# Experts in 47 blocks of 128 slots instead of 31 of 256, and layer 1's projection within its attention

### What does this kernel compute?

```python
def _L1_attn_ref(hidden_states, w_attn, b_attn, la_attn, lb_attn, w_proj, b_proj, la_proj, lb_proj, kv_scale, kv_zero_point):
    ...
    def lora_linear(x, w, b, la, lb):
        return x @ w + b + LORA_SCALE * (x @ la @ lb)
    ...
    attn = jax.nn.softmax(scores, axis=-1)
    out = jnp.einsum('bhqk,bhkd->bhqd', attn, v)
    out = out.transpose(0, 2, 1, 3).reshape(Bn, Tn, C)
    return lora_linear(out, w_proj, b_proj, la_proj, lb_proj)

def _L1_ffn_ref(x, Wg, We_gate, We_up, We_down, Ws_gate, Ws_up, Ws_down, Wsg):
    DIM = 1024; MOE_HID = 512; SHARED_HID = 2048; N_EXPERTS = 16; TOP_K = 2
    ...
    gates = jax.nn.softmax(xt @ Wg.T, axis=-1)
    scores, inds = jax.lax.top_k(gates, TOP_K)
    ...
    g = jnp.einsum('td,ehd->teh', xt, We_gate)
    u = jnp.einsum('td,ehd->teh', xt, We_up)
    h = jax.nn.silu(g) * u
    y_all = jnp.einsum('teh,edh->ted', h, We_down)
    ...
    shared = jax.nn.silu(xt @ Ws_gate.T) * (xt @ Ws_up.T) @ Ws_down.T
    y = y + jax.nn.sigmoid(xt @ Wsg.T) * shared
```

### What was edited?

Three things change. A block of the experts has 128 slots instead of 256, so there are 47; the rows are now the stationary operand and the weights the moving one, 512 columns wide, so the hidden values come out by row and are turned by four transposes before the down product, which runs one block behind. Gate and up weights are not fetched again when the block two before had the same expert. The shared pieces A and B are cut in quarters and spread evenly among the blocks, the last A piece included; the tail keeps four B pieces. In layer 1's attention the LoRA term and the projection of the first 12 of 16 token tiles are issued within the last 128 units, in parts of four or five matmuls, with their sums and statistics on VectorE; four tiles, the normalizing, the turning and the gate stay behind. The gate's weights are loaded earlier, to another place.

```diff
...
-SB = 256
+SB = 128
 NB = 2 * T // SB + NE - 1
...
+        LORA_AT, PART_AT, T1P_AT, HALF_AT, STAT_AT, RQ_AT, NMQ_AT = {}, {}, {}, {}, {}, {}, {}
+        u3_ = UNITS.index((NT - 1, 0, 0))
+        for w_ in range(NT - 1):
+            LORA_AT[u3_ + 2 + 2 * w_] = w_
+            T1P_AT[u3_ + 3 + 2 * w_] = w_
+        for n_ in range(48):
+            i_ = u3_ + 9 + int(n_ * 2.35)
+            t_, p_ = n_ // 4, n_ % 4
+            PART_AT[i_] = (t_, p_)
+            if p_ % 2:
+                HALF_AT[i_ + 1] = (t_, p_ // 2)
+            if p_ == 3:
+                STAT_AT[i_ + 2] = t_
+                if t_ % 4 == 3:
+                    RQ_AT[i_ + 3] = t_ // 4
+                    NMQ_AT[i_ + 4] = t_ // 4
...
+                if l and i in LORA_AT:
+                    pe_lora_p(E, LORA_AT[i], 6 + LORA_AT[i] % 2)
+                if l and i in PART_AT:
+                    pe_proj_part(E, *PART_AT[i], 6)
...
+                if l:
+                    if i in T1P_AT:
+                        dve_t1p(E, T1P_AT[i], 6 + T1P_AT[i] % 2)
+                    if i in PART_AT and PART_AT[i][1] == 0:
+                        dve_scaled1(E, PART_AT[i][0])
+                    if i in HALF_AT:
+                        dve_proj_half(E, *HALF_AT[i], 6)
+                    if i in STAT_AT:
+                        E.wait_ge(pj_e.sem, pj_e.at(1, STAT_AT[i], "x", 1))
+                        dve_stats(E, "p1", STAT_AT[i], XR(STAT_AT[i]))
+                    if i in NMQ_AT:
+                        dve_shift4(E, NMQ_AT[i])
...
-            att_last(E, 1)
-            E.dma_start(out=WG[:, :].rearrange("p (c e) -> p c e", c=NC),
+            E.wait_ge(qn_pe.sem, qn_pe.at(1, NT - 1, NC - 1))
+            E.dma_start(out=WG[:, 0:NC * (NE + 1)].rearrange("p (c e) -> p c e", c=NC),
                         in_=dram["wg"].rearrange("(c p) e -> p c e", p=128)).then_inc(w_gate.sem, w_gate.tick("g", 16))
...
+        def pe_lora_p(E, w, b):
+            bank_free(E, b)
+            E.wait_ge(w_lp.sem, w_lp.at("p"))
+            E.wait_ge(at_n.sem, at_n.at(1, w, NC - 1, "o"))
...
+        def pe_proj_part(E, i, part, b):
+
+            h = part // 2
+            if part == 0:
+                E.wait_ge(w_p.sem, w_p.at(1))
+            if part % 2 == 0:
+                bank_free(E, b + h)
+            for c in range((part % 2) * 4, (part % 2) * 4 + 4):
+                E.matmul(PS[b + h][:, :], XBC(c)[:, i * 128:(i + 1) * 128],
+                         WBP[:, c * D + h * TQ:c * D + (h + 1) * TQ], start=c == 0, stop=False)
+            if part % 2:
+                E.wait_ge(lo_v.sem, lo_v.at("p", i // 4))
+                E.matmul(PS[b + h][:, :], T1P[:, i * 128:(i + 1) * 128], WS2L[:, h * TQ:(h + 1) * TQ],
+                         start=False, stop=True).then_inc(pj_pe.sem, pj_pe.tick((1, i, h)))
+                bank[b + h] = (pj_e, (1, i, "x", h))
+
         def pe_proj1(E):
-            E.wait_ge(at_n.sem, at_n.at(1, NT - 1, NC - 1, "o"))
-            E.wait_ge(w_lp.sem, w_lp.at("p"))
...
             E.wait_ge(w_gate.sem, w_gate.at("g"))
...
+            for k in range(NTT + 2):
+                if k == 2:
+                    pe_lora_p(E, 3, 5)
+                for at, i in ((2, 12), (3, 13), (5, 14), (7, 15)):
+                    if k == at:
+                        for part in range(4):
+                            pe_proj_part(E, i, part, (i % 2) * 2)
+                if k < NTT:
                     pe_turn(E, "p1", k, xn(k), 6 + k % 2)
-                k = i - 4
-                if 0 <= k < NTT:
-                    pe_gate(E, k)
-                if i in (NTT + 1, NTT + 2):
-                    pe_hidden_shared(E, ("A", 0, 0), i - NTT - 1, i - NTT)
+                    if k % 2:
+                        bank[7] = (ln_2, ("p1", k))
+                if k >= 2:
+                    pe_gate(E, k - 2)
+                if k in (NTT - 1, NTT):
+                    pe_hidden_shared(E, ("A", 0, 0), k - NTT + 1, k - NTT + 2)
...
         def act_proj1(E):
...
+            for k in range(NTT + 1):
+
+                if k == 0:
+                    E.wait_ge(at_o.sem, at_o.at(1, len(UNITS) - 1))
+                if k == 4:
+                    E.wait_ge(at_n.sem, at_n.at(1, NT - 1, NC - 1, "o"))
+                if k == 7:
+                    E.wait_ge(pj_pe.sem, pj_pe.at(1, NTT - 1, 1))
+                if k == 8:
+                    E.wait_ge(pj_b.sem, pj_b.at("scaled", NTT - 1))
+                if k == 10:
+                    act_rstd4(E, 3)
+                if k < NTT:
+                    if k % 4 == 0:
+                        E.wait_ge(ln_v.sem, ln_v.at("p1", "nmq", k // 4))
+                    E.activation(xn(k), XR(k), AF.Identity, scale=lm("p1", k, 2), bias=lm("p1", k, 3)).then_inc(
+                        ln_a.sem, ln_a.tick(("p1", "nb", k)))
+                if k >= 2 and k % 2 == 0:
+                    act_take(E, "p1", k - 2, 6)
+
...
+        def dve_proj_half(E, i, h, b):
+            E.wait_ge(pj_pe.sem, pj_pe.at(1, i, h))
+            E.wait_ge(pj_b.sem, pj_b.at("scaled", i))
+            x = XR(i)[:, h * TQ:(h + 1) * TQ]
+            E.tensor_tensor(x, PS[b + h][:, :], x, ALU.add).then_inc(pj_e.sem, pj_e.tick((1, i, "x", h)))
...
+            E.memset(RK[:, 128:130], 0.0).then_inc(r_v.sem, r_v.tick())
+            E.tensor_tensor(RK[:, 130:128 + NB], RK[:, 2:NB], RK[:, 0:NB - 2], ALU.is_equal).then_inc(r_v.sem, r_v.tick())
             step()
+            E.scalar_tensor_tensor(RK[:, 128:128 + NB], RK[:, 128:128 + NB], float(NE * 128), RK[:, 0:NB], ALU.mult,
+                                   ALU.add).then_inc(r_v.sem, r_v.tick())
...
+            E.tensor_scalar(EBI[:, 0:NB], RK[:, 128:128 + NB], col("iota_p"), None, ALU.add).then_inc(r_v.sem, r_v.tick())
...
         def schedule():
...
+            out = [(("A", 0, q), 0, 4) for q in range(5)]
+            rest = [("A", 0, q) for q in range(5, 8)] + [("B", 0, q) for q in range(4)] + [("A", 1, q) for q in range(8)]
+            done = 0
+            for j in range(NB):
+                out.append((("blk", j, 0), 0, 4))
+                end = min(4 * len(rest), 4 * len(rest) * (j + 1) // (NB - 1))
+                while done < end:
+                    lo = done % 4
+                    hi = min(4, lo + end - done)
+                    out.append((rest[done // 4], lo, hi))
+                    done += hi - lo
+            return out + [(("B", 1, q), 0, 4) for q in range(4)]
...
+            elif s == ("B", 1, 0):
+
+                E.wait_ge(h_u.sem, h_u.at("blk", NB - 2, 0))
+            elif s == ("B", 1, 1):
+                E.wait_ge(ex_d.sem, ex_d.at(NB - 1, 1))
...
-                E.wait_ge(h_u.sem, h_u.at("blk", j - 2, 3))
+                E.wait_ge(h_u.sem, h_u.at("blk", j - 2, 0))
...
-                E.wait_ge(ex_d.sem, ex_d.at(j - 1, 3))
+                E.wait_ge(ex_d.sem, ex_d.at(j - 1, 1))
...
         def pe_turn_rows(E, j):
             E.wait_ge(xs_l[j % 2].sem, xs_l[j % 2].at(j))
-            for t in range(2):
...
+            bank_free(E, 6)
+            for c in range(NC):
+                i = E.transpose(ps_bf(6)[:, c * 128:(c + 1) * 128], XSL[j % 2][:, c * 128:(c + 1) * 128], CEYEB[:, :])
+            i.then_inc(ex_t.sem, ex_t.tick(j))
+            bank[6] = (ex_ta, (j,))
+
+        def act_take_rows(E, j):
+            E.wait_ge(ex_t.sem, ex_t.at(j))
+            E.activation(XTS[:, (j % 2) * D:(j % 2 + 1) * D], ps_bf(6), AF.Copy).then_inc(ex_ta.sem, ex_ta.tick(j))
+
+        def pe_hidden(E, j):
+            key = ("blk", j, 0)
+            b = (HX[key] % 2) * 2
+            E.wait_ge(ex_ta.sem, ex_ta.at(j))
+            E.wait_ge(w_gu[j % 2].sem, w_gu[j % 2].at(j))
+            for k in range(2):
+                bank_free(E, b + k)
                 for c in range(NC):
...
-                i.then_inc(ex_t.sem, ex_t.tick((j, t)))
...
+                    o = ((j % 2) * 2 + k) * WS + c * TQ
+                    i = E.matmul(PS[b + k][:, :], XTS[:, (j % 2) * D + c * 128:(j % 2) * D + (c + 1) * 128], WGU[:, o:o + TQ],
+                                 start=c == 0, stop=c == NC - 1)
+                if k == 0:
+                    i.then_inc(h_g.sem, h_g.tick(key))
+                else:
+                    i.then_inc(h_u.sem, h_u.tick(key))
+            bank[b], bank[b + 1] = (h_a, key), (h_v, key)
...
+        def pe_turn_hidden(E, j):
+            E.wait_ge(h_v.sem, h_v.at("blk", j, 0))
+            bank_free(E, 7)
+            for hc in range(4):
+                o = (j % 2) * TQ + hc * 128
+                i = E.transpose(ps_bf(7)[:, hc * 128:(hc + 1) * 128], HB[:, o:o + 128], CEYEB[:, :])
+            i.then_inc(ex_h.sem, ex_h.tick(j))
+            bank[7] = (ex_hv, (j,))
...
         def pe_out(E, j):
+            E.wait_ge(ex_hv.sem, ex_hv.at(j))
             E.wait_ge(w_d.sem, w_d.at(j))
...
+            for dh in range(2):
+                bank_free(E, 4 + dh)
...
+                    o = (j % 2) * TQ + hc * 128
```

(189 more changed lines are left out.)

158 lines of the change are left out of this document (44 added, 114 removed).

### Where does the old version spend its time?

The page is one execution under the profiler, slowest core; times in us unless marked ns, Lnnn a source line. Parts: engine busy times, 40 slices in busy tenths (PEclk is TensorE's granted clock), DMA queues, the critical chain, the costliest instruction groups (busy, mean ns, idle before and its releaser), DMA issues.

```text
span 2833.3 us, 43973 instructions; the slowest of 8 cores (2792.8 to 2833.3 us)
## 1 busy us (share of the span) xinstructions
PE 2460.1 (87%) x15108; PEld 1142.6 (40%) x15108; DVE 1305.3 (46%) x1956; ACT 1394.9 (49%) x2076; POOL 229.5 (8%) x226
## 2 busy tenths in 40 slices
PE   4988999996689999989988898868579999899985
PEld 2433322222334444433332232223236577565654
DVE  3547544326779159434467543327312222222248
ACT  4644778993478048225535688954422211222213
POOL 0000000006000000000000000000311000100132
PEclk9998999998899999989998999989789999999998
DMA  7089988944024574571787501020237766766366
GB/s 166 31 136 171 190 133 130 111 47 93 1 44 76 82 134 75 79 145 29 104 149 112 82 1 31 1 85 1 108 139 258 250 205 230 252 242 208 109 225 236
DMA packets 122723, 347.39 MB, mean 123 GB/s; under 512 B 13552, under 2 KB 62448, under 8 KB 112272
## 3 DMA queue, kind: packets, MB, share of 16 engines
q0 software_dynamic: 63488, 208.40, 38.4%
q1 hardware_dynamic: 57696, 134.94, 15.7%
q10 hardware_dynamic: 1328, 1.26, 0.1%
HBM read 412.42 MB, written 136.84 MB: 194 GB/s over the span
## 4 chain that ended last, share of the span: by engine, by line
PE 69%; DVE 8%; DMA 7%; ACT 7%; issue 6%; another core or an unknown queue 2%; POOL 1%; DVEq 0%; ACTq 0%; POOLq 0%; SPq 0%
PE ps L1312 8%; PE ps L1291 8%; PE ps L1791 7%; PE ps L978 5%; PE ps L1001 5%; PE ps L1918 5%; PE ps L934 4%; PE ps L1944 4%; PE ps L631 4%; DMA WD<-we_d_bf,EBI 4%; ACT PT L1061 4%; PE ps L651 4%; PE ps L1008 3%; PE ps L1831 2%; PE ps L984 2%
## 5 line engine op out<-in xcount | busy, mean ns | idle before, releaser
L1056 ACT ACTIVATE PT<-ps,BIASC 128x512 bf16<-128x512 f32 (+3 forms) x640 | 346.3, 636 | 86.7 <-PE ps L988 47.1
L1061 ACT ACTIVATE PT<-ps,BIAP,KVC 128x1024 bf16<-128x1024 f32 (+1 forms) x320 | 321.8, 1087 | 82.3 <-PE ps L988 51.0
L1805 ACT ACTIVATE SG<-ps 128x256 bf16<-128x256 f32 (+1 forms) x188 | 85.8, 457 | 429.4 <-PE ps L1918 227.9
L978 PE MATMUL ps<-QW,ARK 64*128 64x512 bf16 (+3 forms) x1280 | 234.9, 360 | 66.1 <-ACT PT L1061 43.5
L1001 PE MATMUL ps<-PT,ARV 128*64 128x512 bf16 (+3 forms) x1280 | 244.7, 377 | 13.9 <-DVE OC L1148 8.4
L1008 PE MATMUL ps<-PT,CONES 128*64 128x512 bf16 (+3 forms) x1280 | 230.9, 356 | 4.6
L1291 PE MATMUL ps<-XB,WBF 128*128 128x512 bf16 x1024 | 224.4, 382 | 2.7 <-DVE FR L1365 2.7
L1918 PE MATMUL ps<-XTS,WGU 128*128 128x256 bf16 x1984 | 221.7, 273 | 1.2 <-DVE XTS L1905 1.2
L1312 PE MATMUL ps<-WBF,HID 128*128 128x512 bf16 x1024 | 221.3, 379 | 0.0
L1152 DVE RECIPROCAL LC<-LC 128x512 f32<-128x512 f32 x64 | 214.5, 3352 | 6.6
L1918 PEld LDWEIGHTS ps<-XTS,WGU 128*128 128x128 bf16 x1984 | 194.0, 98 | 29.3 <-issue 1.3
(11 more groups left out here) (259 smaller groups left out, 3491.4 us busy)
## 6 DMA issues: line engine op xcount, KB each, us to landing
we_gu_bf<-we_gu POOLq DMA_DIRECT2D x16, 2048.0 KB, 22.2
WBF<-w_ff POOLq DMA_DIRECT2D x32, 1024.0 KB, 8.8
we_d_bf<-we_d POOLq DMA_DIRECT2D x16, 1024.0 KB, 11.3
x_by_slot<-ZERO SPq DMA_DIRECT2D x2, 7936.0 KB, 165.8
SWa<-ws_gu_bf SPq DMA_DIRECT2D x13, 1024.0 KB, 6.1
WBKV<-w_qkv POOLq DMA_DIRECT2D x4, 2048.0 KB, 24.8
ws_gu_bf<-ws_gu POOLq DMA_DIRECT2D x1, 8192.0 KB, 78.0
XSLa<-x_by_slot SPq DMA_DIRECT2D x16, 512.0 KB
```

The lines of the kernel that those rows point to most:

```text
L978: s = E.matmul(PS[b0 + hi][:, f:TQ], ARK[r, pr * T + kt * 128:pr * T + (kt + 1) * 128], qtile(qw, pr)[r, f:TQ], start=True, stop=not is0 a ...
L1056: E.activation(pt(i, hi)[:, f:TQ], PS[b0 + hi][:, f:TQ], AF.Exp, scale=0.125, bias=BIASC[:, k:k + 1]).then_inc(at_e.sem, at_e.tick((l, i)))
L1061: E.activation(both(i)[:, :, f:TQ], PSALL[:, b0 * TQ:(b0 + 2) * TQ].rearrange("p (h q) -> p h q", h=2)[:, :, f:TQ], AF.Exp, scale=KVC[:, 4 ...
```

### What were the times without the change?

| | |
|---|---|
| time, median of 3 runs | 2850.34 us (2833.97 to 2949.24) |
| profiled execution | 2835.08 us, span of its slowest core 2833.3 us |
| TensorE busy | 2460.1 us, 87% |
| ScalarE / VectorE / GpSimd busy | 1394.9 / 1305.3 / 229.5 us |
| chain that ended last | TensorE 69%, VectorE 8%, DMA 7%, ScalarE 7%, issue 6% |
| moved by DMA | 347.39 MB, mean 123 GB/s |

### What happened to the run time?

Change in run time: -0.73%.

The changed kernel takes 2821.79 us in the median of 20 runs, the kernel before 2834.9 us in the same runs; the ratio of the runs that are compared is 0.9927 (95% interval 0.9907 to 0.9947), a gain of about 20 us where 119 us were forecast. Runs in which one die showed a clearly lower clock are left out of the ratio. The profiled execution took 2807.92 us.

The account below looks back on a forecast made before the run. The prediction took TensorE to bound the kernel where the change acts. From 2834 us it took 64 for the projection and 57 for the blocks, about 2713, and predicted 2715 us, range 2665 to 2785.

Parts of the forecast that it names:

- The blocks' work on TensorE: Experts' blocks: 31 of 11.6 us (361 us) become 47 of 5.9 us (277 us), 84 us less.
- What that work was to be worth: Experts' blocks: a net gain of 55 to 60 us, entered in the sum as 57.
- 30 us for new waits: Blocks: experts' weights want near 300 GB/s against 253, so 30 us taken back as new waits for weights.
- Attention: Layer 1's attention: grows by about 20 us from the projection's matmuls issued within it.
- 52 us of the projection's matmuls: Within attention: TensorE gets some 240 more matmuls of 0.218 us, 52 us.
- a slack of TensorE: Within attention: TensorE's real slack is about a quarter of the 137 us.
- The stage behind attention: Last attention matmul to rank matmul: of 137 us about 84 go, an estimated 50 to 55 stay.
- the projection's move: Attention and the stage behind it together: a net gain of 64 us.
- The tail: End of the kernel: nearly unchanged, since VectorE's sums bound it.

Follow-up runs that it names:

- Halves: The changed kernel with the shared pieces put between the blocks in halves instead of quarters; 2795.2 us, measured once.
- whole pieces: The changed kernel with the shared pieces uncut, one behind about every third block; 2807.69 us, ratio to the kernel before 0.9875.
- the blocks alone: The kernel before with only the experts' part (128 slots, moving weights, quarters), projection, LoRA and gate weights as before; 2842.59 us, ratio 0.9991.

### Why was the prediction wrong?

**The blocks' work on TensorE fell as forecast.** Cutting the experts' 31 blocks of 256 slots into 47 of 128 was to save 84 us of matmuls. By the starts in the timelines a block of 256 took 11.6 us, 31 of them 361 us; one of 128 takes 5.85 us, 47 of them 275 us. That is 86 us less.

**What that work was to be worth was lost to waits for weights; this is the main cause of the outcome, and the step that failed.** The forecast took back 30 us for new waits, estimated from a mean rate of the DMA engines near 300 GB/s. The mean stayed lower than that (197 GB/s in the block stage, 207 before, on core 5) and the waits still grew by twice as much: TensorE stood idle 95.5 us of the stage in place of 38.5. It waited 76.4 us for shared weights, where before it had waited for none of them among the blocks, and 17.3 for the experts' weights, against 35.5 before. What counted was when each buffer comes free. The shared expert's work is cut in pieces, each with a load of weights, and among the blocks these loads have one buffer. Before, two blocks, 23 us, lay between two pieces. With each piece cut in quarters and these spread evenly, a load may start only when the last quarter has run, and the next quarter stands right behind it or one block (5.85 us) later. With the experts' gathers left out the longest wait for such a load on core 5 was 6.1 us; among them it was 15.4.

Two smaller terms close the sum. The last hidden piece of the shared expert moved from the tail into the blocks and took 14 us there, which the forecast put at nothing; the tail shrank by 5. And TensorE's matmuls ran slower behind the long waits (16 of them 6.52 us instead of 3.62; granted clock of the stage 0.93 against 0.98 before, between its levels of 1.2 and 2.4 GHz): with 86 us gone from the blocks and 14 added, its busy time fell by 58, which by difference leaves some 14 us to this. So the stage stayed at 605 us: 86 less, and 57, 14 and 14 more.

That the waits are the cause is shown by taking loads away. With the experts' gathers left out the stage took 518 us and the kernel 0.9612 of the time before (0.9586 to 0.9639); with the shared reloads left out 524 us and 0.9621 (0.9568 to 0.9675). The experts' part put in alone left the time at 0.9991 (0.9946 to 1.0035).

**It isn't only the cut into quarters.** Shared pieces put whole between the blocks end nearly all waits for shared weights, but then the experts' weights are waited for, 71 us on core 5, and the kernel took 0.9875 (0.9746 to 1.0005). Blocks of half the length give the 1 MB and 2 MB loads of a new expert half the time to hide behind, with the same buffers. Halves gave the fewest waits for weights (55 us on core 5) and 2795.2 us, timed once. A second buffer for the shared or the down weights wasn't tried, so it stays open how much of the 80 us it would return.

**Attention grew by 53 us, not 20.** The forecast moved 52 us of the projection's matmuls into the last 128 units of the attention (a unit is one key tile for a pair of heads) and let a slack of TensorE, a quarter of their 137 us, take most of them. Both terms were off. The 48 parts, of four or five matmuls, cost 0.97 or 1.29 us each by the starts, 54 us, and three LoRA steps about 5 more: 59. And the slack was less than half of what was counted on: before, TensorE was busy 114.50 of 130 us there, and waited 15 us for exponentials in the whole stretch; after, it still waits 9.7. A single unit misleads here: its exponential takes 1.087 us and TensorE's three pairs of matmuls 0.88, a fifth less, but TensorE waited at only 73 of the 128 units. 59 less the 5 us of waiting that went away is about the 53 measured; the lower clock of the stretch (0.97, before 1.00) lies within what this leaves uncertain, a few us. TensorE became what bounds the stretch: busy 174.18 of 184 us, ScalarE 134.95.

**The stage behind attention shrank nearly as forecast.** From the last pair of heads to the matmul that starts ranking the tokens by expert it went from 131 to 58 us, where 50 to 55 were forecast. Together with attention the projection's move is worth 20 us in the trace (that matmul at 1990.7 instead of 2010.5 us on core 5, 16 to 29 us earlier on the eight cores), not the 64 that were forecast, and the measured ratios, 0.9927 with it and 0.9991 without, say about the same.

**The tail was rightly called nearly unchanged**: 114.7 to 109.5 us, though a piece of 14 us left it.

### What carries over to other kernels?

When work is cut finer or made shorter, list for each buffer when it comes free and when its next contents are needed, and compare that gap with the load's time among the other transfers; a mean rate well below the peak (197 against 344 GB/s here) did not keep TensorE from waiting. Blocks of half the size halve the gap of every buffer that is filled once per block or per piece, so more buffers or another load order may have to come with them; here only other cuts of the shared pieces were tried. An engine's slack in a pipelined stretch is what it stands idle over the whole of it (15 us here), not a share read off one unit (27 us) or guessed (34); each instruction that is put there costs its full spacing once the slack is used up, and part of the slack stays unused.

### What did the runs show that was not expected?

In every kernel timed here one die loses 20 to 40 us between the rank matmul and the first block, while GpSimd scatters the rows: its four cores take 94 to 113 us for this stretch, those of the other die 71 to 78. In the traces of the kernel before (core 3: 2014.0 to 2120.0) and of the two kernels without some loads it was the first die; in those of the changed kernel, of whole pieces, halves and the blocks alone the second. By the spans on record this goes with the chip and not with the kernel. Whole pieces, halves and the blocks alone were timed on one chip, where the unchanged kernel too had the second die longer in 10 of the 11 runs that enter the ratio (2814 to 2829 us against 2787 to 2801, medians of the four cores). The two kernels without some loads were timed on another, where the unchanged kernel had the first die longer in all 7 runs (2815 to 2825 against 2792 to 2801).

On core 5 of the changed kernel the shared matmuls at 2032.18 us start behind 16.72 us of idle time for which nothing in the profile accounts ("issue"), and VectorE and ScalarE stand too. Core 0 of the same execution, on the other die, runs through the same matmuls:

```profile
2006.21 13.98 PE L1897 MATMUL ps<-XB,SWc 128*128 128x512 bf16 x62
```
